# Small-head attentions: queries and keys split on plain rows, then spread by one-hot products

## The edit

Plain queries and keys (head by head, 8 rows each; the four-wide heads of L2f padded to 8) are computed once, by one fp32 product each (`project_qk`), or come rotated. ScalarE writes their high part and VectorE (GpSimd in L2x) their low part as fp32r tiles of 128x256 (`HL`). Then one-hot fp32r products with 32 rows (`spread_by`), 16 per batch, bring the parts to the four tiles in PSUM, and plain copies of 128x512 (`stack`, by ScalarE, in L0x by VectorE) bring them to `QS` and `KS`. Projection, spread and (outside L2x) V use the same PSUM bank in turn. Two `unit`s per batch stand where there were four, and the places of the preparing steps move. The scaled biases (`NB`, `scalings`) go. In L3x the row of the key mask is also copied to the partitions 0, 32 and 96 by DMA ahead of the stage, since each mask product now has one row.

```diff
@@ -49,9 +49,11 @@
             self.lag, self.values_at, self.out_at, self.ot_at, self.y_at, self.done_at = 0, 3, 12, 14, 15, 17
         else:
             self.lag, self.values_at, self.out_at, self.ot_at, self.y_at, self.done_at = 5, 7, 15, 18, 20, 22
-        early = 0 if clip else 1
-        self.unit_at, self.v_at = [u - early for u in (-6, -4, -2, 0)], -2 - early
-        self.turn_unit_at = (-15, -13)
+        if clip:
+            self.project_at, self.v_at, self.unit_at = -6, -4, (-2, 0)
+        else:
+            self.project_at, self.v_at, self.unit_at = -7, -1, (-5, -3)
+        self.turn_unit_at = (-17, -15)
...
+            add(n, f"{n}_w{w}", 128 if small_head(a) else a.tiles * 128)
             if a.bias:
-                add(n, f"{n}_b{w}", a.tiles)
+                add(n, f"{n}_b{w}", 1)
...
-        NB = sb("NB", [P, 2, 4])
+        HL = sb("HL", [P, 2, 2, S], F32R)
+        spread_by = sb("spread_by", [P, 2, 2, P], F32R)
...
+                def low_part(b):
+                    for k in range(2):
+                        pool.wait_ge(sem("t_hi"), at("t_hi", 2 * b + k + 1))
+                        nc.gpsimd.tensor_tensor(HL[:, k, 1, :], KT[:, 2 * (b % 2) + k, :], HL[:, k, 0, :].bitcast(F32),
+                                                ALU.subtract).then_inc(sem("t_lo"), 1)
...
-                def turn_unit(b, k):
-                    x, bank = "qk"[k], (XB_BANK, FB_BANK)[k]
-                    if k == 0:
+                def turn_unit(b, o):
+                    x = "kq"[o]
+                    if x == "q":
                         pe.wait_ge(sem("t_xT"), at("t_xT", b + 1))
-                    if b >= 2:
-                        pe.wait_ge(sem("t_stack"), at("t_stack", 4 * (b - 2) + 4 if k == 0 else 4 * (b - 1) + 1))
-                    elif b == 1:
-                        pe.wait_ge(sem("t_read"), at("t_read", k + 1)) if k == 0 else pe.wait_ge(sem("t_stack"), at("t_stack", 1))
+                    if b or o:
+                        pe.wait_ge(sem("t_read"), at("t_read", 2 * b + o))
+                    if b >= 2 and x == "k":
+                        pe.wait_ge(sem("t_stack"), at("t_stack", 4 * (b - 1)))
                     src = source(b) if x == "k" else xT[:, :]
                     for half, turn in enumerate(("", "r")):
-                        mm = nc.tensor.matmul(PS[:, bank, half * S:(half + 1) * S], w(f"{n}_cw{x}{turn}"), src,
+                        mm = nc.tensor.matmul(PS[:, XB_BANK, half * S:(half + 1) * S], w(f"{n}_cw{x}{turn}"), src,
                                               start=True, stop=True)
                     mm.then_inc(sem("t_turn_psum"), 1)
+                def project_qk(b):
+                    pe.wait_ge(sem("t_xT"), at("t_xT", b + 1))
+                    if b and a.clip:
+                        pe.wait_ge(sem("t_stack"), at("t_stack", 4 * b))
+                    elif b:
+                        pe.wait_ge(sem("t_V"), at("t_V", b))
+                    for k, x in enumerate("qk"):
+                        mm = nc.tensor.matmul(PS[:, XB_BANK, k * S:(k + 1) * S], w(f"{n}_w{x}"),
+                                              source(b) if x == "k" else xT[:, :], start=True, stop=True)
+                    mm.then_inc(sem("t_proj_psum"), 1)
                 def unit(b, u):
-                    x, t0 = units[u]
-                    bank = XB_BANK if u % 2 else FB_BANK
-                    if a.rope:
-                        pe.wait_ge(sem("t_rope"), at("t_rope", 2 * b + 2))
-                    elif u == 0:
-                        pe.wait_ge(sem("t_xT"), at("t_xT", b + 1))
-                    if u == 0 and b >= 3:
-                        pe.wait_ge(sem("t_on"), at("t_on", b - 2))
-                    if u == 0 and b:
-                        pe.wait_ge(sem("t_stack"), at("t_stack", 4 * (b - 1) + 3))
-                    if u == 1:
-                        if a.rope and b + 1 < B:
-                            pe.wait_ge(sem("t_read"), at("t_read", 2 * (b + 1) + 1))
-                        elif b:
+                    if a.clip and b == 0 and u == 0:
+                        pe.wait_ge(dve_consts, 3)
+                    if a.keymask and b == 0 and u == 0:
+                        pe.wait_ge(small_loaded, 96 + 48)
+                    if u:
+                        pe.wait_ge(sem("t_stack"), at("t_stack", 4 * b + 2))
+                    elif a.rope:
+                        pe.wait_ge(sem("t_read"), at("t_read", min(2 * (b + 2), 2 * B)))
+                    elif a.clip:
+                        pe.wait_ge(sem("t_V"), at("t_V", b + 1))
+                        if b >= 2:
+                            pe.wait_ge(sem("t_on"), at("t_on", b - 1))
+                    if u == 0 and not a.clip:
+                        if b >= 3:
+                            pe.wait_ge(sem("t_on"), at("t_on", b - 2))
+                        if b:
                             pe.wait_ge(sem("t_stack"), at("t_stack", 4 * b))
-                    if u == 2:
-                        if a.rope and b + 1 < B:
-                            pe.wait_ge(sem("t_read"), at("t_read", 2 * (b + 1) + 2))
-                        else:
-                            pe.wait_ge(sem("t_stack"), at("t_stack", 4 * b + 1))
-                        if a.clip and b >= 2:
-                            pe.wait_ge(sem("t_on"), at("t_on", b - 1))
-                    if u == 3:
-                        pe.wait_ge(sem("t_V"), at("t_V", b + 1))
-                    rhs = KT[:, 2 * (b % 2) + "qk".index(x), :] if a.rope else source(b) if x == "k" else xT[:, :]
-                    masked = a.keymask and x == "k"
-                    for t in range(2):
-                        o = PS[:, bank, t * S:(t + 1) * S]
-                        mm = nc.tensor.matmul(o, w(f"{n}_spread" if a.rope else f"{n}_w{x}", (t0 + t) * P, (t0 + t + 1) * P), rhs,
-                                              start=True, stop=not masked)
-                        if masked:
-                            mm = nc.tensor.matmul(o, mask_rowb, kmaskb[:, b * S:(b + 1) * S],
-                                                  start=False, stop=True)
+                    for k, x in enumerate("qk"):
+                        if u == 0 and (a.rope or k == 0):
+                            pe.wait_ge(sem("t_lo"), at("t_lo", 2 * b + (k + 1 if a.rope else 2)))
+                        masked = a.keymask and x == "k"
+                        for part in range(2):
+                            for t in range(2):
+                                r = slice(32 * (2 * u + t), 32 * (2 * u + t) + 32)
+                                mm = nc.tensor.matmul(PS[:, XB_BANK + t, k * S:(k + 1) * S], spread_by[r, k, part, :], HL[r, k, part, :],
+                                                      start=part == 0, stop=part == 1 and not masked)
+                        for t in range(2 if masked else 0):
+                            row = slice(32 * (2 * u + t), 32 * (2 * u + t) + 1)
+                            mm = nc.tensor.matmul(PS[:, XB_BANK + t, k * S:(k + 1) * S], mask_rowb[row, :],
+                                                  kmaskb[row, b * S:(b + 1) * S], start=False, stop=True)
                     mm.then_inc(sem("t_unit_psum"), 1)
                 def project_v(b):
-                    pe.wait_ge(sem("t_stack"), at("t_stack", 4 * b + 2))
                     src = source(b)
+                    if a.clip:
+                        pe.wait_ge(sem("t_lo"), at("t_lo", 2 * b + 2))
+                    elif not a.rope:
+                        pe.wait_ge(sem("t_stack"), at("t_stack", 4 * b + 4))
+                    elif b >= 2:
+                        pe.wait_ge(sem("t_outputs"), at("t_outputs", 4 // G * (b - 1)))
                     for j in range(2):
-                        mm = nc.tensor.matmul(PS[:, XB_BANK, j * a.vcols:(j + 1) * a.vcols], src[:, j * P:(j + 1) * P],
-                                              w(f"{n}_wv"), start=True, stop=True)
+                        mm = nc.tensor.matmul(v_psum(a, j), src[:, j * P:(j + 1) * P], w(f"{n}_wv"), start=True, stop=True)
                     mm.then_inc(sem("t_V_psum"), 1)
...
-                        pe.wait_ge(sem("t_stack"), at("t_stack", min(4 * (b + 2) + (1 if a.clip else 3), 4 * B)))
+                        pe.wait_ge(sem("t_stack"), at("t_stack", min(4 * (b + (2 if a.clip else 3)), 4 * B)))
...
-                def high(b, k):
-                    x, t0 = "qk"[k % 2], 2 * (k // 2)
+                def high(b):
+                    if b:
+                        act.wait_ge(sem("t_unit_psum"), at("t_unit_psum", 2 * b))
+                    act.wait_ge(sem("t_rope"), at("t_rope", 2 * b + 2)) if a.rope else                         act.wait_ge(sem("t_proj_psum"), at("t_proj_psum", b + 1))
+                    for k, x in enumerate("qk"):
+                        if a.rope:
+                            ins = nc.scalar.copy(HL[:, k, 0, :], KT[:, 2 * (b % 2) + k, :])
```

(155 more changed lines are left out.)

81 lines of the change are left out of this document (39 added, 42 removed).

## The computation

```python
Q = (x_q @ W_Q + b_Q).reshape(B, L, 16, 8).transpose(0, 2, 1, 3)
K = (x_k @ W_K + b_K).reshape(B, S, 16, 8).transpose(0, 2, 1, 3)
V = (x_v @ W_V + b_V).reshape(B, S, 16, 8).transpose(0, 2, 1, 3)
scores = jnp.einsum('bhld,bhsd->bhls', Q, K) / jnp.sqrt(8.)
attn = jax.nn.softmax(scores, axis=-1)
ctx = jnp.einsum('bhls,bhsd->bhld', attn, V)
out = ctx.transpose(0, 2, 1, 3).reshape(B, L, 128) @ W_O + b_O
...
x = _layernorm(x + out, axis=-1)
```

## Baseline

| what | value |
|---|---|
| median of 3 runs | 1992.05 us (1991.03 to 1994.91) |
| the profiled execution, its span | 1994.3 us |
| TensorE, VectorE, ScalarE, GpSimd busy | 82%, 69%, 55%, 33% |
| one batch in L0x, from its score products (83.7 to 273.0 us, 63 steps of 64) | 24.0 us |
| one batch in L1x, from one VectorE piece in the chain of waits to its like (724.99 to 742.83 us) | 17.84 us |
| one batch in L2x, from its maxima (1154.9 to 1320.4 us, 63 steps of 64) | 21.0 us |
| one maximum of 128x1024 on VectorE; one exponential of 128x1024 on ScalarE | 1.22 us; 1.02 us |

### One profiled run, no edit

How to read it: one execution, slowest core, us unless ns; L and a number is a source line. 1 busy time by engine, 2 the same in 40 slices (tenths; PEclk the granted TensorE clock), 3 DMA queues, 4 the chain that set the end, 5 groups by cost and what they waited for, 6 DMA issues and landing times.

```text
span 1994.3 us, 34315 instructions
## 1 busy us (share of the span) xinstructions
PE 1630.2 (82%) x12460; PEld 1171.7 (59%) x12460; DVE 1369.3 (69%) x3108; ACT 1104.9 (55%) x2288; POOL 663.5 (33%) x757
## 2 busy tenths in 40 slices
PE   6488770829999788879998899988989997888875
PEld 5344440717888555657887667765559974555542
DVE  2567752147777799568999667758964456478877
ACT  4488850206677477448788245546764441146645
POOL 1344426177888212234656402220000010101223
PEclk9699985969999999987788999999999998979985
DMA  2200010100000000010000100000000000000000
GB/s 91 102 12 12 6 49 27 55 20 17 1 1 1 1 2 1 4 38 1 1 1 1 59 2 1 2 11 1 2 1 1 1 17 1 16 1 2 1 1 22
DMA packets 10423, 29.27 MB, mean 15 GB/s; under 512 B 2113, under 2 KB 6663, under 8 KB 9361
## 3 DMA queue, kind: packets, MB, share of 16 engines
q1 hardware_dynamic: 8210, 24.98, 3.5%
q0 software_dynamic: 2048, 2.12, 0.4%
HBM read 23.92 MB, written 5.24 MB: 15 GB/s over the span
## 4 chain that ended last, share of the span: by engine, by line
PE 43%; DVE 20%; POOL 11%; issue 9%; ACT 4%; DMA 0%; POOLq 0%; DVEq 0%; ACTq 0%
PE PS L1112 5%; PE PS L1194 4%; DVE negmax L2400 4%; PE PS L1254 3%; POOL big L743 3%; PE PS L1464 3%; PE PS L1475 3%; DVE V L2911 3%; POOL big L731 3%; POOL big L739 2%; PE PS L1710 2%; PE PS L1276 2%; DVE QS L2460 2%; PE PS L1268 2%; PE PS L1169 1%
## 5 line engine op out<-in xcount | busy, mean ns | idle before, releaser
L1910 ACT ACTIVATE big<-PS 128x1024 f32<-128x1024 f32 (+1 forms) x256 | 248.1, 970 | 135.9 <-PE PS L1205 135.4
L2400 DVE TENSOR_REDUCE negmax<-PS 128x4 f32<-128x1024 f32 x192 | 234.6, 1222 | 43.0 <-PE PS L1194 41.6
L635 POOL TENSOR_TENSOR rstd<-veps,mhalf 128x2 f32<-128x2 f32 x80 | 57.5, 719 | 428.1 <-DVE veps L2278 427.5
L1194 PE MATMUL PS<-KS,QS 32*128 32x256 f32 (+1 forms) x1152 | 134.7, 320 | 47.2 <-DVE negmax L2400 40.8
L1194 PEld LDWEIGHTS PS<-KS,QS 32*128 32x128 f32 x1152 | 86.5, 188 | 123.2 <-DVE negmax L2400 87.5
L1205 PE MATMUL PS<-QS,KS 32*128 32x256 f32 (+1 forms) x1152 | 133.4, 319 | 1.0 <-ACT big L1910 1.0
L1254 PE MATMUL PS<-big,V 128*32 128x256 f32 (+1 forms) x2048 | 133.7, 380 | 0.0
L1966 ACT ACTIVATE KS<-PS,NB,W 128x256 fp32r<-128x256 f32 x160 | 81.4, 560 | 76.9 <-PE PS L1112 48.0
L661 POOL TENSOR_TENSOR res<-resb,XB 128x256 f32<-128x256 f32 x24 | 17.4, 726 | 301.6 <-ACT resb L1980 301.6
L1966 ACT ACTIVATE QS<-PS,NB,W 128x256 fp32r<-128x256 f32 x160 | 81.4, 560 | 42.1 <-PE PS L1112 42.1
L1112 PE MATMUL PS<-xT,W 128*128 128x256 f32 x320 | 90.4, 408 | 13.2 <-ACT xT L1949 11.3
(11 more groups left out here) (421 smaller groups left out, 4514.8 us busy)
## 6 DMA issues: line engine op xcount, KB each, us to landing
W<-in_wpack SPq DMA_DIRECT2D x1, 4180.0 KB, 13.7
W<-in_wpack SPq DMA_DIRECT2D x1, 2836.5 KB, 9.0
W<-in_wpack SPq DMA_DIRECT2D x1, 2560.0 KB, 8.6
W<-in_wpack SPq DMA_DIRECT2D x3, 772.0 KB, 5.0
mask_i<-in_mask SPq DMA_DIRECT2D x8, 256.0 KB, 2.7
W<-in_wpack SPq DMA_DIRECT2D x1, 1798.0 KB, 7.0
x_tok<-in_x SPq DMA_DIRECT2D x1, 1024.0 KB, 5.1
ctxT<-in_ctx SPq DMA_DIRECT2D x1, 1024.0 KB, 7.3
```

The source lines that it names most:

```text
L1194: mm = nc.tensor.matmul(PS[:, MAXB[half], o], QS[r, bm % 2, tm, j * P:(j + 1) * P], KS[r, bm % 2, tm, k], start=not a.causal, stop=last)
L1910: nc.scalar.activation(PX[:, T % 2, 2 * p:2 * p + 2, 0:cols], PS[:, exp_banks(g)[0]:exp_banks(g)[0] + 2, 0:cols], ACT.Exp, scale=a.scale). ...
L2400: ins = nc.vector.tensor_reduce(negmax[:, h:h + 2, :].rearrange("p h j -> p (h j)"), banks.rearrange("p h (j k) -> p (h j) k", j=2), AX.X, ...
```

## Timing with the edit

New time over old: 0.9723, so faster.

| | before | after |
|---|---|---|
| median (runs) | 1993.48 us (4, 1991.03 to 1995.06) | 1938.47 us (4, 1932.22 to 1948.23) |
| ratio, 95% interval | | 0.9723 (0.9699 to 0.9747) |
| the profiled execution, its span | 1994.3 us | 1946.3 us |
| TensorE, VectorE, ScalarE, GpSimd busy | 1630, 1369, 1105, 664 us | 1585, 1293, 1056, 680 us |
| granted TensorE clock, mean | 0.896 | 0.873 |

The kernel is 55 us faster. The profiled execution after is the slowest of its four.

The account below looks back on a forecast made before the run. It took ScalarE to bound L0x, VectorE (TensorE close behind) L1x and L2f, and TensorE L2x. Savings of 36 (L1x, L2f, L3x), 16 (L2x) and 16 us (L0x), 68 - 5 = 63, gave 1929 us, between 1895 and 1965.

Parts of the forecast that it names:

- VectorE's freed time: Across the five small-head attentions: the 63 us saved in sum would be mostly time freed on VectorE.
- Engine work in L1x and L2f: Per batch, VectorE gives back 2.6 us of 16.8 and TensorE saves 1.4; L1x falls from 17.85 toward 16.3 us.
- L1x and L2f give 12 us each: Two of the three stages (with L3x) forecast to save 8 x 1.5 us each, 36 us for the three.
- L3x: Small-head stage forecast to do like L1x: 1.5 us less per batch over 8 batches.
- L0x: Small-head stage leaning on ScalarE: ScalarE loses 3 us of 21 per batch, VectorE stays level, stage gives 8 x 2 = 16 us.
- L2x: Small-head stage leaning on TensorE: TensorE saves 2.55 us and VectorE 3.5 per batch; stage gives 8 x 2 = 16 us.
- The way to the other side: Eight hand-overs per batch through one PSUM bank pair: non-rotating batches 20 us, kernel about 2040; chance of slower 0.07.
- One more hand-over chain at each start: Each stage starts through one more hand-over chain, costing about 1 us, 5 us in all.

## Afterwards

### Why the prediction was right, and where its steps missed

The prediction was 1929 us, between 1895 and 1965; the kernel took 1938.47 us, 55 us less than before where 63 had been forecast. The main cause is of the kind named, less work on the engine that bounds each stage: in the profiled executions L0x took 18.4 us less than before, L2x 13.6 and L3x 18.5. That this is mostly VectorE's freed time, as the prediction said, did not hold. VectorE pieces put back in L1x, L2f and L3x lengthened their steady batches by 1.0, 0.7 and about 1.0 us, some 21 us over 8 batches of each (an estimate from these three). The rest is TensorE's in L2x, in part ScalarE's in L0x, and the key mask's in L3x. The sum came near the measured time with some luck: L1x and L2f lost 6.7 us in the profiled execution where 24 were to be won, L3x won 6.5 us more than forecast, and 5 us that were to be lost at the starts of the stages were not lost.

1. **Engine work in L1x and L2f: right in kind, each size somewhat large.** The step said that VectorE loses 2.6 us per batch where nothing is rotated, TensorE 1.4 us, and that a batch of L1x falls from 17.85 to 16.3 us. In a steady batch of L1x at full clock VectorE's busy time fell from 16.8 to 14.7 us and TensorE's from 15.7 to 14.5, and the batch fell to 16.7 us; L2f's fell from 16.4 to 15.5. With six VectorE pieces of 0.48 us per batch put back, which made VectorE slightly fuller than before the change (17.0 us), they returned to 17.6 and 16.2 us: some four fifths of the gain in these two stages hang on VectorE's freed time. TensorE's work counts too, so the shares do not add up: 0.5 us more of it per batch made L1x's batch 0.5 us longer. The spread products cost 0.1 us each, not 0.13.

2. **The step that failed: L1x and L2f give 12 us each.** It took the granted clock, 1.00 in both stretches before, as given. After the change L1x ran at 0.88, some 32 to 35 us of it at half clock (1.2 GHz), and took 140.3 us instead of 136.8; L2f ran at 0.89 and took 130.9 instead of 127.7. That the clock does it is shown by the same instructions: the first batch of L1x, 113 matmuls, took 20.8 us at a granted clock of 0.58, and 15.2 us at 0.96 in a run in which only L3x, a later stage, had been edited. That the clock falls at all comes with the change as far as five profiles show it: with L1x and L2f as before the change both had 1.00 in both profiles, with both as changed L1x had 0.88, 0.88 and 0.96 and L2f 0.89, 0.97 and 0.95. The stages took 132.5 to 140.3 and 123.2 to 130.9 us in these three, so the size of the loss differs from one execution to the next: L2f won 4.5 us in one of them and lost 3.2 in another.

   With four more throwaway products in each of the first steps of these stages the first batch of L1x had 32 matmuls more and took 17.3 us at 0.96, and the kernel took 1925.45 us (ratio to before 0.9654, 0.9629 to 0.9680, against 0.9723, 0.9699 to 0.9747, for the change alone). But the 15.2 us at 0.96 came without them, in a single run of 1918.51 us in which only the key mask (0.1 us per batch) was left out, so it is not shown that the added products kept the clock up.

   Ahead of the half clock in the first batch of L1x the trace shows TensorE idle for 1.50, 0.73 and 0.78 us between short groups, and for 1.24 and 1.40 us ahead of the later stretches; pauses of 1.50 and 0.73 us stood at the same place in the run that took 15.2 us. The Trainium skill (TensorE: Matmul & The Clock Gate, Part 1: The HAM clock gate) puts it as "the default state is throttled, and activity releases the throttle"; the trace fits this in that pauses stand ahead of the half clock, but no run here tells what decides between 0.58 and 0.96. That less work on TensorE is what lets the clock fall is likely but not shown: work doubled inside the units kept L1x at 0.98 but not L2f, which then took 138.4 us.

3. **L3x: right in sign, too small.** It was forecast like L1x, 1.5 us per batch; it gave 2.4 (19.3 to 16.9 us). The prediction did not ask why a batch of L3x was 1.4 us longer than one of L1x, which has the same work but for the key mask. Without the mask products a batch took 17.85 us before the change and 16.8 after it, so 1.3 of the 2.4 us are the mask's: before, each one-row product followed an fp32 product of 128 rows, and two such fp32 products with two mask products took 1.67 us to the next group, where the two alone took 0.97. After it, the mask products stand behind products of 32 rows, and the next group starts 0.84 us after the unit's start with or without them. The Trainium skill (TensorEngine Tiling, Key Properties) states that "Changing tiling mode (not just tile) drains the TensorE"; that would fit these 0.7 us, though no run here tells the drain from the mask products' own time.

4. **L0x: right in size, its cause shown in part.** ScalarE was to lose 3 us of 21 per batch and the stage 16 us. ScalarE's busy time fell by 18.7 us over the stage (some 2.5 per batch), the stage by 18.4. With the copies moved to ScalarE (13.7 us more busy) it took 182.5 instead of 170.9 us, although VectorE had 12 us less to do. At the same granted clock of 0.93, however, a batch took 25.1 us before, 22.8 after, and 23.8 with these copies on ScalarE, so ScalarE's time accounts for 1.0 of 2.3 us there. TensorE also had 1.9 us less to do; whether that gave the rest was not tested.

5. **L2x: right, a little under.** 2 us per batch of TensorE's 2.55 were to be won; it was 2.1 (21.9 to 19.8 us), 13.6 us over the stage. TensorE's busy time fell from 21.7 to 19.5 us per batch and the batch with it, and with the spread products issued twice it was busy for 20.4 us of 20.4. VectorE was to give back 3.5 us per batch here and gave 2.2, which cost nothing, as it does not bound the stage.

6. **The way to the other side** was that eight hand-overs through one pair of PSUM banks stretch a batch to 20 us. Not so: 16.7 us at full clock. What they cost was not measured by itself; but of the 2.15 us that VectorE was freed of in a batch of L1x about 1 us became waiting, as the batch fell by only 1.2.

7. **One more hand-over chain at each start, 5 us in all: not seen.** From the last score product or maximum of one small-head stage to the first of the next, the kernel took 1.1 us less ahead of L1x, 1.1 ahead of L2x and 3.2 ahead of L3x, and L0x began at 78.8 us instead of 83.7. Why these are shorter no run tells. Ahead of L2f it took 37.6 us at a clock of 0.68 where it had taken 31.0, but 29.1 to 30.8 us in the five other profiles of variants of the changed kernel.

What stays open: why the clock falls in one execution and not in another of the same instructions, and so how much of the 8 us between forecast and result is the change's own and how much is the luck of four executions (1932 to 1948 us, where those before stayed within 4 us; the single run without the key mask took 1918.51).

### What to carry to other kernels

Where a change takes work off TensorE in a stretch whose granted clock was just kept at full, put a price on the clock: look at the rows of the first batches. More throwaway products there may pay, but they cost time themselves (2.1 us in the first batch of L1x at the same clock), so compare several executions. When two stages do the same but for one detail, compare their batches before forecasting them alike. A stage that an edit leaves alone is a free control: read the same stretch in every profile before a difference is put down to the edit. And compare batches at the same granted clock: a stage that ran at a lower clock looks as if the edit had cost more than it did.

### What the runs showed of the hardware

One batch of 113 unchanged matmuls took 15.2 us at a granted clock of 0.96 and 20.8 us at 0.58. Executions of the changed kernel spread over 16 us, those of the kernel before over 4 us; the changed L1x and L2f are stretches where the clock can fall either way. Two bf16 products of one row and 256 columns, recorded at 0.28 us each, lengthened a group of two fp32 products of 128 rows from 0.97 to 1.67 us when one followed each of them; behind a group of eight 32-row products they did not move the next group, which began 0.84 us after the group's start with and without them.
